# Earlier row scatters, side work spread anew and pad clears moved in a mixture-of-experts kernel

**Profiler page.** How to read it: one execution, slowest core, us unless ns; L and a number is a source line. 1 busy time by engine, 2 the same in 40 slices (tenths; PEclk the granted TensorE clock), 3 DMA queues, 4 the chain that set the end, 5 groups by cost and what they waited for, 6 DMA issues and landing times.

```text
span 393.2 us, 6842 instructions
## 1 busy us (share of the span) xinstructions
PE 325.8 (83%) x2012; PEld 292.6 (74%) x2012; DVE 215.5 (55%) x439; ACT 171.4 (44%) x285; POOL 147.0 (37%) x169
## 2 busy tenths in 40 slices
PE   0199999989978887788999299999999969897940
PEld 0078888878866777788999299999997858685730
DVE  5756769688759836559433023433321544745651
ACT  5636483655545527245556146656652112020100
POOL 2301020383677774015440000000002777777770
PEclk9998999999988989689999679999999999999995
DMA  7946063635965364126564344454322454554542
GB/s 254 295 148 160 4 169 99 171 107 178 216 170 177 131 221 134 53 96 200 179 216 145 118 125 136 135 154 144 108 81 73 129 161 148 159 151 133 161 150 77
DMA packets 38642, 57.64 MB, mean 147 GB/s; under 512 B 5200, under 2 KB 29776, under 8 KB 38608
## 3 DMA queue, kind: packets, MB, share of 16 engines
q1 hardware_dynamic: 29872, 30.98, 24.7%
q0 software_dynamic: 8736, 26.22, 24.0%
HBM read 33.07 MB, written 24.12 MB: 145 GB/s over the span
## 4 chain that ended last, share of the span: by engine, by line
PE 45%; POOL 13%; issue 12%; DMA 10%; DVE 9%; ACT 7%; SPq 2%; POOLq 0%; DVEq 0%; ACTq 0%
PE ps L1161 11%; PE ps L1162 10%; PE ps L1163 10%; POOL front L395 6%; POOL xg L395 4%; PE ps_d L1187 3%; PE ps L1316 3%; POOL x_slots L383 3%; DMA w_lo<-w_all 2%; DMA xg<-y_rows,y_i 2%; PE ps_d L1316 2%; PE ps_r L1204 2%; PE ps_d L1359 2%; PE ps L1359 2%; DMA base<-w_all 2%
## 5 line engine op out<-in xcount | busy, mean ns | idle before, releaser
L1161 PE MATMUL ps<-w_hi,parts 128*128 x288 | 89.7, 311 | 0.5 <-ACT works L645 0.4
L383 POOL DMA_INDIRECT x_slots<-base,slot_i x64 | 67.4, 1053 | 51.8 <-issue 38.7
L1162 PE MATMUL ps<-w_hi,parts 128*128 x288 | 83.4, 289 | 0.0
L1163 PE MATMUL ps<-w_lo,parts 128*128 x288 | 83.1, 289 | 0.0
L1187 PE MATMUL ps_d<-w_down,works 128*128 128x256 f32 x256 | 61.8, 390 | 6.3 <-DVE works L1069 6.3
L395 POOL DMA_INDIRECT xg<-y_rows,y_i x28 | 27.2, 973 | 105.3 <-issue 104.7
L1161 PE MATMUL ps<-x_hi,w_hi 128*128 128x512 f32 x128 | 55.3, 432 | 9.5 <-DMA w_lo<-w_all 5.6
L1187 PEld LDWEIGHTS ps_d<-w_down,works 128*128 128x128 f32 x256 | 49.1, 195 | 14.7 <-DVE works L1069 7.5
L1161 PEld LDWEIGHTS ps<-w_hi,parts 128*128 128x128 f32 x288 | 57.8, 201 | 1.3 <-issue 1.2
L1162 PEld LDWEIGHTS ps<-w_hi,parts 128*128 128x128 f32 x288 | 57.5, 200 | 0.0
L1163 PEld LDWEIGHTS ps<-w_lo,parts 128*128 128x128 f32 x288 | 57.1, 198 | 0.0
(11 more groups left out here) (127 smaller groups left out, 477.7 us busy)
## 6 DMA issues: line engine op xcount, KB each, us to landing
xg<-x_slots SPq DMA_DIRECT2D x72, 128.0 KB, 2.5
y_rows<-works SPq DMA_DIRECT2D x36, 256.0 KB, 2.2
w_lo<-w_all POOLq DMA_DIRECT2D x10, 512.0 KB, 5.7
x<-x_t SPq DMA_DIRECT2D x16, 256.0 KB, 4.1
xg<-w_all POOLq DMA_DIRECT2D x8, 512.0 KB, 6.9
out<-base SPq DMA_DIRECT2D x16, 256.0 KB, 2.4
base<-w_all SPq DMA_DIRECT2D x2, 512.0 KB, 6.7
x_slots<-zeros SPq DMA_DIRECT2D x1, 1024.0 KB, 16.9
```

Of the source, the lines that this page charges most:

```text
L383: nc.gpsimd.indirect_dma_start(x_slots, bass.IndirectOffsetOnAxis(ap=slot_i[:, k, r * RT + t:r * RT + t + 1], axis=0), base[:, rows_at(g) ...
L1161: nc.tensor.matmul(out, x_hi, w_hi, start=start, stop=False, skip_group_check=True)
L1162: nc.tensor.matmul(out, x_lo, w_hi, start=False, stop=False, skip_group_check=True)
L1163: return nc.tensor.matmul(out, x_hi, w_lo, start=False, stop=stop, skip_group_check=True)
```

**Starting point.**

| what | value |
|---|---|
| time, median of 3 runs | 393.59 us (392.85 to 399.59) |
| time of the profiled execution | 394.92 us |
| its span | 393.2 us |
| TensorE (PE) busy | 325.8 us, 83% |
| VectorE (DVE) busy | 215.5 us, 55% |
| ScalarE (ACT) busy | 171.4 us, 44% |
| GpSimd (POOL) busy | 147.0 us, 37% |
| chain that ended last | PE 45%, POOL 13%, issue 12%, DMA 10%, DVE 9%, ACT 7% |

**Task.**

```python
rates = relu(x) * 0.001
c = cond[:, None, :] + cumsum(rates, axis=1)
x1 = x + (floor(c) - previous_floor) / 0.001         # along the sequence
shared = silu(x1 @ w1) * (x1 @ w3) @ w2              # 256 -> 512 -> 256
s = sigmoid(concat([x1, cond]) @ router_W)
topk_idx = top_k(s + router_bias, 2)
gates = s_sel / (s_sel.sum() + 1e-9)
h = gelu(x1 @ W1e[e]); y = h @ W2e[e]                # for each of 8 experts
out = x1 + (shared + routed) / 3                     # routed: gates times y
```

**Patch.** The scatter of routing batches 0 and 1 is tied to shared sub-steps that come up to one group sooner, and its transfers stand elsewhere among the weight loads. Pads are cleared in two halves, behind the loads issued at steps 15 and 16, no longer ahead of step 20's loads. The weight splits 7 and 8, row copies, logits, ranks and the scores of the last batch move among the sub-steps and steps 0 to 8; the routing work of the last batch on VectorE is preceded by pauses in the order of work. Hidden values 0 and 1 of group 4 go to another buffer, and half of group 4's first product moves behind the last expert products.

```diff
+    PADS = 15
+        first_hid = front_flat[:, 0:2 * GT].rearrange("p (b s) -> p b s", b=2)
+        def hid_of(g, b):
+            return first_hid[:, b, :] if g == NS and b < 2 else hid[:, b, :]
 # SyncE
-            def clear_pads():
+            def clear_pads(a):
+                sp.wait_ge(s_list, STAGES)
                 sp.wait_ge(s_const, CONSTS)
-                for a in range(0, E, 4):
-                    _, loaded = nc.values_load_multi_w_load_instructions(
...
-                    if n == STAGES - 1:
-                        clear_pads()
                     sp.wait_ge(s_scat[n], 16 * 2 * RT)
...
                     load_tiles(s + 3)
+                if s in (PADS, PADS + 1):
+                    clear_pads(4 * (s - PADS))
 # GpSimd
                     if r < 2:
-                        shared_step(2 + r, t)
+                        shared_step(1 + r + (t + 4) // 8, (t + 4) % 8)
                     else:
-                        expert_step(2 + t // 2 if r == 2 else 8 + t, t % 2 == 1)
+                        expert_step((3 if r == 2 else 10) + t // 2, t % 2 == 1)
...
+                if u == 2:
+                    pool.wait_ge(s_down, NS * SB + 2)
...
-            for k in range(SHARED_CHUNKS, SHARED_CHUNKS + 4):
+            for k in range(SHARED_CHUNKS, SHARED_CHUNKS + 3):
                 add_w(k)
                 load_w(k + 2)
             scatter(0, 0, 4)
-            for k in range(SHARED_CHUNKS + 4, NCHUNK):
+            add_w(SHARED_CHUNKS + 3)
+            load_w(SHARED_CHUNKS + 5)
+            scatter(0, 4, RT)
+            for k in range(SHARED_CHUNKS + 4, SHARED_CHUNKS + 6):
                 add_w(k)
-                if k + 2 < NCHUNK:
-                    load_w(k + 2)
-                scatter(0, 4 + k - SHARED_CHUNKS - 4, 5 + k - SHARED_CHUNKS - 4)
-            for r in range(1, ROUTES):
+                load_w(k + 2)
+            scatter(1, 0, 4)
+            for k in range(SHARED_CHUNKS + 6, NCHUNK):
+                add_w(k)
+            scatter(1, 4, RT)
+            for r in range(2, ROUTES):
                 scatter(r)
 # ScalarE, beside the groups: split_w(7) from (2, 7) to (2, 5), split_w(8) from (3, 0) to (2, 7)
 # ScalarE, beside the steps: round_up(7, .) from step 2 to 3, copy_rows(6, 0) from 4 to 3,
 #   scores(3) from 5 to 6, copy_rows(7, 0) from 7 to 6; silu(NS, 0) behind the last copy of y
 # VectorE
                 yield from front_x1(6)
+                yield from front_scans(7)
                 yield from place(2)
-                yield from front_scans(7)
...
                 yield from tile_list(2)
+                yield 0.8
                 yield from keep_logits(3)
+                yield 2.4
                 yield from choose(3)
+                yield 3.6
                 yield from place(3)
...
-                    if g == NS and b < 2:
+                    if g == NS + 1 and b < 2:
                         dve.wait_ge(s_yst[b], 16 * STEPS // 2)
-                    nc.vector.tensor_tensor(hid[:, b, :], act[:, b % 2, :], ps[2 * (b % 2) + 1][:, :],
+                    nc.vector.tensor_tensor(hid_of(g, b), act[:, b % 2, :], ps[2 * (b % 2) + 1][:, :],
 # TensorE, beside the steps
                 if s == 0:
                     to_rows(5, 0)
-                    ranks(2)
                 elif s == 1:
                     to_rows(5, 1)
+                    ranks(2)
                 elif s == 3:
                     to_rows(6, 0)
+                elif s == 4:
                     logits(6)
-                elif s == 4:
+                elif s == 5:
+                    logits(7)
                     to_rows(6, 1)
-                    logits(7)
                 elif s == 6:
                     to_rows(7, 0)
+                elif s == 7:
                     ranks(3)
-                elif s == 7:
+                elif s == 8:
                     to_rows(7, 1)
...
-                        up(NS, 0)
+                        up(NS, 0, (0,))
                     if 3 <= s:
...
                         products(ps[3], ht_hi[(s - 3) % 2], ht_lo[(s - 3) % 2], s - 3, CC * C).then_inc(s_edn, 1)
+                    if s == STEPS + 2:
+                        up(NS, 0, (1,))
```

More of the change, by code:

```diff
@@ L276, in load_rows @@
                     row_of.pop(2 * s + n - 6, None)
-            def clear_pads():
+            def clear_pads(a):
+                sp.wait_ge(s_list, STAGES)
                 sp.wait_ge(s_const, CONSTS)
-                for a in range(0, E, 4):
-                    _, loaded = nc.values_load_multi_w_load_instructions(
-                        pad_i[0:1, a:a + 4], engines=[mybir.EngineType.SP], min_val=0, max_val=DUMMY - P)
-                    for n in range(4):
-                        sp.dma_start(x_slots[bass.ds(loaded[n], P), :], zeros[:, :]).then_inc(s_pad, 16)
+                _, loaded = nc.values_load_multi_w_load_instructions(
+                    pad_i[0:1, a:a + 4], engines=[mybir.EngineType.SP], min_val=0, max_val=DUMMY - P)
+                for n in range(4):
+                    sp.dma_start(x_slots[bass.ds(loaded[n], P), :], zeros[:, :]).then_inc(s_pad, 16)
             def load_tiles(s):
@@ L564, in beside @@
                         make_rates(5, 1)
+                    elif at == 5:
+                        split_w(7)
                     elif at == 6:
@@ L571, in beside @@
                         copy_rows(3, 1)
-                        split_w(7)
+                        split_w(8)
                 elif g == 3:
-                    if at == 0:
-                        split_w(8)
-                    elif at == 2:
+                    if at == 2:
                         split_w(9)
@@ L584, in beside @@
                         round_up(6, 0)
+                        scores(2)
                         round_up(6, 1)
-                        scores(2)
                         copy_rows(4, 1)
@@ L608, in experts_beside @@
                     copy_rows(5, 1)
-                elif s == 2:
+                elif s == 3:
                     round_up(7, 0)
                     round_up(7, 1)
-                elif s == 4:
                     copy_rows(6, 0)
@@ L615, in experts_beside @@
                     copy_rows(6, 1)
+                elif s == 6:
                     scores(3)
-                elif s == 7:
                     copy_rows(7, 0)
@@ L639, in experts @@
                                              ACT.Copy).then_inc(s_ehhi, 1)
-                    if s == STEPS + 2:
-                        silu(NS, 0)
                     if 3 <= s:
@@ L645, in experts @@
                         nc.scalar.activation(y_sb[:, (s - 3) % 2, :], ps[3][:, :], ACT.Copy).then_inc(s_ey, 1)
+                    if s == STEPS + 2:
+                        silu(NS, 0)
                     experts_beside(s)
@@ L1168, in w_ready, with up @@
                 pe.wait_ge(s_wlo[k], 16)
-            def up(g, b):
+            def up(g, b, halves=(0, 1)):
                 after(pe, s_hid, g * SB + b - 1)
-                for half in range(2):
+                for half in halves:
                     for c in range(CC):
@@ L1178, in up @@
                                      c == 0, c == CC - 1)
-                last.then_inc(s_up, 1)
+                if 1 in halves:
+                    last.then_inc(s_up, 1)
             def down(g, b):
@@ L1186, in down @@
                 for t in range(TT):
-                    last = nc.tensor.matmul(ps_d[t // 2][:, (t % 2) * C:(t % 2 + 1) * C], hid[:, b, t * P:(t + 1) * P],
+                    last = nc.tensor.matmul(ps_d[t // 2][:, (t % 2) * C:(t % 2 + 1) * C], hid_of(g, b)[:, t * P:(t + 1) * P],
                                             w_down[:, b * C:(b + 1) * C], start=b == 0 and t % 2 == 0,
```

**Effect.** New time over old: 0.9606, so faster.

The changed kernel takes 376.54 us (median of ten runs, 373.30 to 378.41) where the kernel before takes 393.21 us beside it (387.85 to 399.59): a ratio of 0.9606, 95% interval 0.9559 to 0.9653. Ratios in this document leave out executions more than 1.5% above the fastest of the same kernel, so one may differ from the quotient of the medians.

What follows compares the result with a forecast made beforehand. The prediction took TensorE to bound the kernel where the change acts; 10 us (step 20), 9 (steps 4 to 10), 4 (group 3's end), 2 (steps 0 to 4) and 1.5 (end) made 26.5 us off, to 367 us, range 357 to 379.

Steps and rivals of the forecast that it cites:

- The bound and the pace: Expert stage: TensorE is the limit, an undisturbed step of two tiles takes 3.78 us with TensorE busy throughout.
- The end of group 3: TensorE's 2.2 us wait for a row copy held by batch 0's scatter; with its clock, 4 us to win.
- Steps 0 to 10: Earlier scatter and side work spread anew: perhaps 2 us from steps 0 to 4, 9 us from steps 4 to 10.
- The pads: Eight pad clears delaying step 20's loads: moved to steps 15 and 16, SyncE keeps three steps of lead; 10 us won.
- The end: Half of group 4's first product, moved behind the last expert products, was to win 1.5 us.
- The strongest way to a slower time: Last batch's list after step 15: 10 us stay, late weight chunk adds 15 us, 402 us; slower 0.03.

**Why the prediction held, and where it was too large.**

The main cause of the gain is that the rows of routing batches 0 and 1 reach their expert slots sooner. With the new order of scatters and weight loads alone the kernel took 382.44 us where the one before took 394.68 us on the same chip: 12.2 us, where the whole change lowers the median by 16.7 us. The traces agree: 13.8 of the 19.5 us between them were won ahead of step 10, where the pads have no part. The gains of the parts overlap and are no shares of a sum: the side work spread anew took 6.3 us off by itself, and for the pad clears moved by themselves the runs disagree (below).

The prediction forecast a gain of 26.5 us to 367 us, with a range of 357 to 379 us; the time was 376.54 us, near the upper end. It had the direction and the places right, and one term much too large: of the 7.0 us by which the traces fall short of the forecast, 6.2 are the pads'.

**The bound and the pace held.** The prediction read TensorE as the limit of the expert stage, with 3.78 us for an undisturbed step. Steps 22 to 35, which the change does not touch, take 49.04 us before and 49.06 us after, 3.77 us a step. The gain lies in stretches where TensorE stood still or ran at the low clock.

**The end of group 3: 4 us forecast, 4.61 measured.** In the code ScalarE's copy of group 4's rows may overwrite old rows only when batch 0 has been scattered. In the kernel before, the timeline shows ScalarE and then TensorE standing for it (idle time before the row and what ended it in brackets; "issue" means that no releaser is seen):

```profile
112.69 0.60 ACT L499 ACTIVATE base<-ps_t 128x512 f32<-128x512 f32 x1 [5.32 <-issue]
...
113.43 0.63 PE L1215 MATMUL ps_t<-ident,x 128*128 128x128 f32 x4 [2.20 <-ACT base L499]
```

Behind it the clock fell. The stretch from 114 to 118 us in the kernel before (busy us and rows of PE, of its weight loads PEld, of DVE, ACT and POOL, granted clock, DMA share, GB/s):

```profile
114.00:118.00 4.00, 4.00 (x13) 3.17 (x12) 3.12 (x11) 3.38 (x7) 3.09 (x4) 0.57 0.54 162
```

A granted clock of 0.57 is mostly the lower of its two levels, 1.2 and 2.4 GHz; from 106 to 110 us, ahead of the gap, it was 1.00. An idle TensorE is here paid twice, once as the gap and once in the work after it. The Trainium skill, page "TensorE: Matmul & The Clock Gate", section "What's actually happening", says that the clock is gated to half after idleness and freed by activity; the trace agrees, with 0.57 behind this gap, and with 0.50 from 225 to 230 us behind the gap of 7.6 us at step 20. In the changed kernel the last scatter of batch 0 starts at 85.72 us, where it started at 108.72 us; the row copy no longer waits, and step 0 begins at 114.57 us, where it began at 119.18.

**Steps 0 to 10: 11 us forecast, 9.2 measured, and by luck so near: two errors nearly cancel.** The prediction gave 2 us to steps 0 to 4 and 9 us to steps 4 to 10; the traces say 5.52 and 3.68. The first error is one of booking: the wait of step 4 for batch 1's rows (2.3 us, with the clock behind it) ends where step 4's mark stands, so it belongs to the first stretch. The change also takes the logits of group 6, 1.85 us of TensorE, from step 3 to step 4 (they start at 134.05 us before, ahead of step 4's 138.19, and at 134.62 after, behind its 128.06), so that much only changed stretch. The last scatter of that batch starts at 130.14 us before and at 113.77 us after, and step 4 no longer waits. The second: the prediction counted on the wait for the prefixes of the last batch to shrink with the side work spread anew. It did not:

```profile
153.80 0.43 PE L1241 MATMUL ps_r<-member,earlier 128*128 128x64 f32 x2 [3.64 <-DVE prefix L795]
```

It is 3.64 us before and after. TensorE's ranks (each token's place among those of its expert) follow a chain on VectorE of small dependent operations, from 148.26 us to the prefixes' end near 153.8 us, which itself waits for ScalarE's scores; the change moved ranks, scores and choice together, and so kept the distance between them. With the ranks alone moved one step later the wait went, steps 4 to 10 fell from 36.6 to 31.6 us, and the kernel took 371.25 us: this wait, with the clock behind it, cost about 5 us (5.0 by these two traces, 5.3 by the medians).

Within these steps the gains of the parts do not add. The earlier scatters alone bring steps 0 to 10 from 59.3 to 51.9 us and the side work alone to 55.7 us; together they reach 50.1 us, 9.2 us less than before and not 11.0.

**The pads: 10 us forecast, 3.8 measured. This is the step that failed.** Pads are the unfilled rows of the slots; SyncE clears them in eight transfers, which the kernel before issues right ahead of step 20's loads. The prediction said that at steps 15 and 16 the clears leave SyncE three steps of lead, and that the whole loss at step 20 goes. The code loads three steps ahead in number, but each turn of SyncE (one pass of its loop, one for each step) first stores the result of the step three back, which by the code TensorE makes only during the current one. The loads of step 20 come in turn 17. In the run with the clears in turns 12 and 14, where nothing is late, the store ahead of them issued at 197.32 us, the loads at 199.39, and TensorE used the tiles at 204.37 us: 5.0 us, or 1.3 steps, and part of this is the transfer itself. In the changed kernel the chain of waits runs through SyncE's queue (start and duration in us; SPq L288 fetches register values for the pads, L291 issues the clears, L314 stores results, L277 fetches values for the tiles, L308 loads tiles):

```profile
192.08 0.31 SPq L288
...
193.61 0.37 SPq L291
...
195.59 0.45 SPq L314
...
197.21 0.30 SPq L288
...
198.72 0.36 SPq L291
...
200.31 1.75 DMA x_slots<-zeros
...
202.15 0.33 SPq L277
...
203.69 0.35 SPq L308
...
204.26 2.86 DMA xg<-x_slots
...
207.17 1.12 PE ps L1333 x4
```

From 192.08 to 203.69 us SyncE is never free: half of the clears takes 3.5 us (192.08 to 195.59), the other half as long, and then step 20's loads wait for the last clear to land and for 1.5 us of register values. So TensorE waits 3.8 us where it waited 7.6 us, and steps 16 to 22 take 28.80 us where 22.65 were expected. With the halves in turns 12 and 14 these steps take 22.77 us and the kernel takes 371.80 us: the forecast of a plain stretch was possible, only not at this place. What the move as made is worth, the traces of steps 16 to 22 bound: with the eight clears ahead of step 20's loads they took 31.2 to 33.3 us in four kernels (32.6 in the kernel before) and TensorE waited 6.9 to 8.2 us at step 20; with the two halves at steps 15 and 16 they took 27.7 to 28.8 us in three, and it waited 3.8 to 3.9 us. That is some 4 us, and in none of the seven a plain stretch. The times are looser. With the clears put back in front of step 20 the changed kernel took 379.60 us, 3.1 us more by the medians and no more by the ratios. In the kernel before, moving them alone gave three runs from 391.10 to 392.90 us, one of them traced, with a wait of 3.85 us at step 20, and three from 383.33 to 387.33 us, near the prediction's 10 us below 394.68; why these were faster stays open.

**The end: 1.5 us forecast, 1.37 measured.** Half of group 4's first product and its activation, moved behind the last expert product, bring the last store and with it the first gather 1.37 us closer to step 35. No run tried it alone, but it repeats: by the timelines, step 35 to the first gather takes 17.5 to 17.6 us in the four traces without the edits at the end and 16.2 us in the four with them. The new buffer for the first hidden values ends VectorE's wait of 5.9 us for the stores of results, but VectorE then stands 6.0 us at the same place for ScalarE's activation, which now comes later. From the first gather to the end the kernel takes 91.33 us where it took 91.62 us: GpSimd's gathers, at about 0.96 us each with 0.30 us between them, set that part.

**The strongest way to a slower time**, a list of the last batch that comes after step 15, did not come about: VectorE finished it at about 168 us, near the start of step 11, and no expert weights were waited for at step 0. Its price of 402 us does not follow from its own terms either: 10 us that stay and 15 us more make 392 us of the forecast 367.

**What to carry to other kernels.**

How far ahead a queue runs is read from the times at which it issues and at which the data is used, not from the number in the loop: a store in the same queue that waits for the newest result takes the lead away. Before work is moved into a queue "with slack", add up one turn of that queue (register values, issues, waits for landing) and compare it with the step; work that does not fit is spread over more turns and placed sooner. When a consumer waits for a chain of small operations, moving both keeps the wait; move the consumer alone.

**What the runs showed of the hardware.**

Fetching four register values for transfers took SyncE about 1.4 us (192.08 to 193.46 us in the changed kernel), more than the issue of a 128 KB transfer, which took 0.33 to 0.37 us with some 0.2 us around it. The Trainium skill, page "DMA: Bandwidth & Descriptors", section "Latency and other measured facts", gives a floor of about 600 ns for a `tensor_load`; whether these fetches are that instruction no run here shows, and the four together took more than one such floor.

The gaps cost more than themselves: taking away 3.8 us of waiting at step 20 shortened steps 16 to 22 by 6.0 us, and taking away 3.6 us in front of the ranks shortened steps 4 to 10 by 5.0 us. These are differences of single executions; steps 4 to 10 also differed by 1.5 us between two executions that share the code of these steps (36.4 and 37.9 us).
